# PSUM banks in a fused attention and routed-experts kernel: exps from a ring of four banks, maxima from a ring of two

**Profile.** How to read it: one execution, slowest core, us unless ns; L and a number is a source line. 1 busy time by engine, 2 the same in 40 slices (tenths; PEclk the granted TensorE clock), 3 DMA queues, 4 the chain that set the end, 5 groups by cost and what they waited for, 6 DMA issues and landing times.

```text
span 594.4 us, 11648 instructions
## 1 busy us (share of the span) xinstructions
PE 497.0 (84%) x3705; PEld 209.4 (35%) x3706; DVE 438.0 (74%) x1013; ACT 399.7 (67%) x879; POOL 262.4 (44%) x537
## 2 busy tenths in 40 slices
PE   3457998899989998998999899999998726999960
PEld 1311232223322322332233233222322316999960
DVE  7689988687878798788879888888980342776750
ACT  2304789578868886886888688777778404788860
POOL 6400513063565265446625553522414160377774
PEclk9656999999999999999999999999999956999995
DMA  6455217931161163116214411531100022122200
GB/s 157 103 170 187 57 55 237 277 91 39 62 184 42 38 195 77 49 40 196 57 37 130 123 48 49 184 81 38 55 2 1 2 64 51 46 69 55 64 33 15
DMA packets 48657, 51.35 MB, mean 86 GB/s; under 512 B 8174, under 2 KB 36305, under 8 KB 48604
## 3 DMA queue, kind: packets, MB, share of 16 engines
q1 hardware_dynamic: 45756, 46.19, 26.5%
q0 software_dynamic: 2272, 4.24, 2.1%
q10 hardware_dynamic: 576, 0.27, 0.2%
HBM read 28.64 MB, written 22.00 MB: 85 GB/s over the span
## 4 chain that ended last, share of the span: by engine, by line
PE 56%; DVE 13%; POOL 11%; issue 9%; ACT 6%; DMA 3%; SPq 1%; POOLq 0%; ACTq 0%; DVEq 0%
PE ps L1286 14%; PE ps L1248 8%; PE ps L1266 7%; DVE negm L739 7%; PE ps L1501 6%; PE ps L1510 5%; PE ps L1276 5%; POOL routed L581 4%; ACT probs L1062 4%; DVE negm L745 2%; PE ps L1374 2%; POOL parts L523 2%; DMA ks<-k_rows 2%; PE ps L1345 1%; PE ps L1323 1%
## 5 line engine op out<-in xcount | busy, mean ns | idle before, releaser
L739 DVE TENSOR_REDUCE negm<-ps 128x1 f32<-128x512 f32 x480 | 306.3, 683 | 63.8 <-PE ps L1248 62.8
L1062 ACT ACTIVATE probs<-ps 128x512 f32<-128x512 f32 x512 | 278.0, 597 | 84.3 <-PE ps L1276 84.3
L1248 PE MATMUL ps<-ks,qs 64*128 64x512 bf16 x512 | 185.5, 399 | 18.6 <-DMA ks<-k_rows 10.4
L1266 PE MATMUL ps<-qs,ks 64*128 64x512 bf16 x512 | 163.8, 386 | 16.9 <-ACT probs L1062 16.8
L1276 PE MATMUL ps<-q_low,k_low 64*128 64x512 bf16 x512 | 151.1, 381 | 0.0
L1286 PE MATMUL ps<-probs,vs 128*32 128x512 f32 x1024 | 137.2, 608 | 0.0
L1248 PEld LDWEIGHTS ps<-ks,qs 64*128 64x128 bf16 x512 | 46.7, 95 | 127.0 <-DVE negm L739 54.2
L542 POOL CAST negm_p<-negm 128x16 bf16<-128x16 f32 x32 | 6.3, 195 | 146.9 <-DVE negm L739 126.6
L1180 ACT ACTIVATE rest<-ps,probs 128x128 f32<-128x128 f32 x156 | 44.9, 384 | 13.0 <-PE ps L1501 12.8
L1266 PEld LDWEIGHTS ps<-qs,ks 64*128 64x128 bf16 x512 | 32.7, 94 | 50.9 <-ACT probs L1062 49.7
L1276 PEld LDWEIGHTS ps<-q_low,k_low 64*128 64x128 bf16 x512 | 42.6, 95 | 22.5 <-DMA q_low<-mrow 0.7
(11 more groups left out here) (178 smaller groups left out, 568.9 us busy)
## 6 DMA issues: line engine op xcount, KB each, us to landing
qs<-q_rows SPq DMA_DIRECT2D x64, 128.0 KB
ks<-k_rows SPq DMA_DIRECT2D x64, 128.0 KB
q_rows<-parts SPq DMA_DIRECT2D x14, 384.0 KB, 3.0
k_rows<-parts SPq DMA_DIRECT2D x14, 384.0 KB, 4.0
probs<-routed SPq DMA_DIRECT2D x39, 65.0 KB, 1.8
x_sb<-z SPq DMA_DIRECT2D x8, 256.0 KB, 5.4
w_sb<-w SPq DMA_DIRECT2D x1, 2048.0 KB, 9.2
q_rows<-parts SPq DMA_DIRECT2D x7, 256.0 KB, 3.6
```

The costliest lines, as they stand in the source:

```text
L739: V.tensor_reduce(negm[:, v % 2, i % 2, i // (2 * QB), i // 2 % QB:i // 2 % QB + 1], ps[:, max_bank(v, i), :], AX.X, ALU.max, negate=True) ...
L1062: A.activation(probs[:, GRP * (kc % 2) + head, :], ps[:, exp_bank(s, i), :], ACT.Exp, scale=SCALE)\
L1248: T.matmul(ps[:, bank, :], qs[r, g, j, P * qb:P * (qb + 1)], ks[r, g, j, :], start=True, stop=True).then_inc(sm["max_ok"], 1)
L1266: T.matmul(ps[:, exp_bank(s, i), :], ks[r, g, j, keys], qs[r, g, j, :], start=True, stop=False)
```

**Starting point.**

| quantity | value |
|---|---|
| median time of three runs | 597.99 us |
| profiled execution, its own time | 596.28 us |
| span of the profiled execution | 594.4 us |
| mean granted TensorE clock | 0.933 |
| TensorE matmul busy | 497.0 us (84%) |
| VectorE busy | 438.0 us (74%) |
| ScalarE busy | 399.7 us (67%) |
| maximum reductions (line 739) | 306.3 us busy, 63.8 us idle just before them |
| exps (line 1062) | 278.0 us busy, 84.3 us idle just before them |

**Task.**

```python
zn = (z - mu) / jnp.sqrt(var + 1e-05) * ln_w + ln_b
qkv = (zn @ W_qkv + b_qkv).reshape(b, n, 3, H, DH)
q = qkv[:, :, 0].transpose(0, 2, 1, 3)
k = qkv[:, :, 1].transpose(0, 2, 1, 3)
v = qkv[:, :, 2].transpose(0, 2, 1, 3)
scores = jnp.einsum('bhqd,bhkd->bhqk', q, k) * scale
attn = jax.nn.softmax(scores, axis=-1)
msa = jnp.einsum('bhqk,bhkd->bhqd', attn, v)
msa_cat = msa.transpose(0, 2, 1, 3).reshape(b, n, d)
out = msa_cat @ W_proj + b_proj
return z + out
...
x = _layernorm(x + attention(x, ...), axis=-1)
x = _layernorm(x + experts(x, ...), axis=-1)
```

**Modification.** One of the six banks is given from the maxima's ring to the exps' ring. Nothing but the two constants changes; the rings' bank numbers and TensorE's waits are worked out from them.

```diff
-EXP_BANKS, MAX_BANKS = 3, 3
+EXP_BANKS, MAX_BANKS = 4, 2
```

**Estimate beforehand.** No engine is full in the attention; TensorE's fixed order stops at banks not yet read. Bare slots +12 us, VectorE's extra work +2, gains in the last eight and late-ScalarE slots 3: +11, so 609 us, range 597 to 621.

**Effect.** Change in run time: +2.0%.

The changed kernel takes 609.49 us (median of four runs, 607.87 to 612.3) against 597.97 us before: a ratio of 1.0196 with a 95% interval of [1.0173, 1.022]. It is slower by 11.5 us. The profiled execution has a span of 608.3 us against 594.4 us, so 13.9 us are to be found in the trace (this execution's own time is 610.17 us against 596.28; the medians lie 11.5 us apart). Both traces hold 11,648 instructions, and the granted clock of TensorE is no lower (mean 0.943 against 0.933): no work was added, it waits more.

What follows compares the result with a forecast made beforehand.

Steps and rivals of the forecast that it cites:

- A bare slot grows by about 0.2 us: Attention slot without other work: third and fourth maxima wait for the first and second reductions; 2.84 us grows by about 0.2.
- The fourth exp bank wins nothing where there are maxima, and wins in the last eight slots: Removing the exp wait, about 0.5 us, wins nothing beside maxima; last eight slots and late-ScalarE slots gain 3 us together.
- About 60 bare slots at 0.2 us, 12 us: Of the attention's 128 slots, about 60 have no other stage's matmuls to cover the wait; 0.2 us each, 12 us.
- VectorE's other work adds 2 us: In some bare slots VectorE has other operations between its reductions, which adds an estimated 2 us in all.
- Other stages' matmuls cover the new wait: In some ten of a sequence's sixteen slots, matmuls between second and third maximum cover the new wait, as the old one.
- The rival that only the exps' waits would count (589 us): Reductions usually done when TensorE comes; a fifth of the exps' 45.3 us gained, 589 us; chance of over 0.2% faster 0.15.

**Why the prediction was right in its sum and wrong in several of its terms.**

The prediction was 609 us, 11 above the kernel before; measured were 609.49 us, 11.5 above. The main cause of the slowdown is the third maxima bank that is gone: a bank is asked for again before its reduction is over, and TensorE, which works in a fixed order, stands still with the scores and the value product behind it. Two changes show it. With the maxima's ring cut from three banks to two and the exps' ring left at three, the kernel took 613.12 us, 15 above the kernel before, with the same bare slots as the change. With the reductions cut from 0.68 to 0.42 us, the four and two banks took 585.5 us against 592.44 us with three and three, so that the exchange brought 6.9 us instead of costing 11.5. Over the attention TensorE's waits for a reduction rose from 88 to 203 while those of score matmuls for an exp fell from 63 to 6.

In what follows, a maximum is a matmul whose scores VectorE reduces. A slot is TensorE's fixed order for 128 keys: four maxima, two pairs of score matmuls and a value product. It is bare when no other stage's matmuls stand between its second and third maximum. The sums over slots are those of the two profiled executions, whose times (596.28 and 610.17 us) lie 13.9 us apart, 2.4 more than the medians.

- *A bare slot grows by about 0.2 us, since the third maximum waits for the first reduction and the fourth for the second, with the product about 2.07 us after the slot's start.* Right where VectorE has little but maxima: the product went at 2.08 us, and such slots grew from 2.83 to 3.08 us. Wrong in the slot that it was read from, which is one where VectorE starts the gate. There the second matmul of the second pair went 1.40 us after the slot's start (forecast 1.37), but the fourth maximum at 2.09 us (1.72) and the product at 2.41 us (2.07), and the slot grew by 0.57 us, from 2.83 to 3.40. The step that failed took the two reductions to follow each other at once. Two small gate operations lie between them. The same slot in the kernel after:

```profile
264.88 0.39 PE L1248 MATMUL ps<-ks,qs 64*128 64x512 bf16 x1
...
265.31 0.69 DVE L739 TENSOR_REDUCE negm<-ps 128x1 f32<-128x512 f32 x1 [1.45 <-PE ps L1248]
...
265.92 0.18 DVE L795 TENSOR_TENSOR logits<-ps,gb_sb 128x32 f32<-128x32 f32 x1
...
266.06 0.39 PE L1248 MATMUL ps<-ks,qs 64*128 64x512 bf16 x1 [0.35 <-DVE negm L739]
266.06 0.60 PE L1266 MATMUL ps<-qs,ks 64*128 64x512 bf16 x2
...
266.13 0.19 DVE L799 TENSOR_REDUCE top<-logits 128x4 f32<-128x32 f32 x1
266.24 0.68 DVE L739 TENSOR_REDUCE negm<-ps 128x1 f32<-128x512 f32 x1
...
266.97 0.39 PE L1248 MATMUL ps<-ks,qs 64*128 64x512 bf16 x1
...
267.29 0.64 PE L1286 MATMUL ps<-probs,vs 128*32 128x512 f32 x4
```

- *The fourth exp bank wins nothing where there are maxima, and wins in the last eight slots.* Right. Against two maxima banks with three exp banks it brought 3.6 us (613.12 to 609.49, though the intervals of the two ratios overlap), and in the trace the last slots alone fell by 4.2 us (24.8 to 20.6); the prediction had 3 us for these and others together.
- *About 60 bare slots at 0.2 us, 12 us.* The price was right, the count a little high. From the first product on there are 54 bare slots with maxima. In 41 of them VectorE has next to nothing else. One of the 41 waits for a load of keys and fell from 5.73 to 4.76 us, as the load ended at its own time; the other 40 grew by 8.0 us, 0.20 each.
- *VectorE's other work adds 2 us.* This term was mis-sized: the 13 bare slots with the residual's addition or the gate's first steps grew by 9.4 us, of which 2.6 are their share at 0.2 us each and 6.8 are the extra. The residual in the kernel before and in the kernel after:

```profile
229.35 0.39 PE L1248 MATMUL ps<-ks,qs 64*128 64x512 bf16 x1
...
230.38 0.68 DVE L767 TENSOR_TENSOR y_sb<-ps,x_sb 128x512 f32<-128x512 f32 x1
...
230.65 0.39 PE L1266 MATMUL ps<-qs,ks 64*128 64x512 bf16 x1 [0.26 <-ACT probs L1062]
...
230.98 0.68 DVE L739 TENSOR_REDUCE negm<-ps 128x1 f32<-128x512 f32 x1
```

```profile
236.73 0.39 PE L1248 MATMUL ps<-ks,qs 64*128 64x512 bf16 x1
...
237.15 0.69 DVE L739 TENSOR_REDUCE negm<-ps 128x1 f32<-128x512 f32 x1 [0.46 <-PE ps L1248]
...
237.76 0.68 DVE L767 TENSOR_TENSOR y_sb<-ps,x_sb 128x512 f32<-128x512 f32 x1
...
238.36 0.68 DVE L739 TENSOR_REDUCE negm<-ps 128x1 f32<-128x512 f32 x1
...
239.10 0.39 PE L1248 MATMUL ps<-ks,qs 64*128 64x512 bf16 x1 [0.38 <-DVE negm L739]
...
239.41 1.06 PE L1286 MATMUL ps<-probs,vs 128*32 128x512 f32 x8
```

  The residual's 0.68 us lies between the first and the second reduction. With two banks the fourth maximum waits for the second reduction, which the residual puts off by 0.60 us, and the slot went from 2.83 to 3.68 us. With three banks the fourth maximum needed only the first reduction, and the residual ran in the shade of the exp wait.
- *Other stages' matmuls cover the new wait.* Right for the 24 slots that compute the next q, k and v (83.9 us both before and after), and for the gate's transposes. Wrong for the slots with the transposes to tokens and channels, which grew by 3.0 us over 21 of them, 0.27 and 0.15 us in two of each three; in this stretch VectorE also normalises the attention output between its reductions. With short reductions the 3.0 us are gone. The slots with the ranks grew by 0.4 us.
- *Not in the prediction:* the slot with the projection became shorter, by 2.9 us over seven. TensorE waits there for the rows of maxima of a later unit, which come by way of GpSimd, and its length varies: 4.8 to 5.1 us before in all sequences but the last, 4.1 to 5.1 us after. I take it that this wait ended at its own time and swallowed part of the delay collected before it; no run tested that, and the seven took 27.8 to 34.1 us in the other kernels that were run, 27.8 in one that differs from the kernel after only in that most value products are cut into halves. The first product was 1.3 us later. Of this, 1.2 us is there before the rings divide the banks, while both kernels use all six alike (50.04 against 51.28 us), so the exchange is not its cause.

Added up in the trace, the loss in slots with maxima is 8.0 + 2.6 + 6.8 + 3.0 + 0.4 us, where the prediction had 12 + 2. Against it stand 4.2 us in the last slots, where it had 3, and the 3.9 us by which the projection's slots and the one with the load of keys became shorter, which it did not have; with the later first product this gives the 14.0 us. That the sum met the measured time within 0.5 us is in part luck: an effect of VectorE's other work that was much too small was made up for by slots that became shorter for a reason not thought of. The rival that only the exps' waits would count (589 us) failed because VectorE did not have its reductions done when TensorE came.

The Trainium skill, Perfetto Trace Analysis, section Optimization Strategy, says that the same gap repeated on the engine that should be full can mean too few buffers in SBUF or PSUM. The trace agrees: in the kernel after the gap ahead of the third maximum returns in every bare slot, with the bank's reader as its releaser. The same page, section Matmul Optimizations, says to see that all eight PSUM banks are used. Here a bank given to the exps instead of lying idle made about 3.6 us, and the same bank taken from the maxima and left idle cost 15 us, so the side that gets it matters more than that it is used.

**What to carry to other kernels.**

When two rings share the banks, a bank's worth is not the total of waits on its side: write down, for each wait in the fixed order, when it would end if the other one were gone. Here the wait for the exp and the new wait for the reduction end within 0.2 us of each other in the same place, so one could be lifted only by meeting the other. Count the time from one writing of a bank to the next (here 1.17 us) against the distance that the issue order leaves between the two, and add whatever the reader has to do in between, since in a shallow ring the writer inherits it. Look for such operations in each kind of slot, since the slot that a forecast is read from may not be a typical one. Moving the stalled matmul elsewhere in the order is not free either: see first what it would come between and what covers its wait now. With the maxima moved behind the scores and the product the kernel took 638.19 us, and with them spaced out between halves of the product 622.7 us.

**What the runs showed of the hardware.**

- A matmul on 64 rows that follows one on the other 64 rows starts within 0.01 us of it (70.11 and 71.28 us in the kernel after, with both score matmuls), and one pair of score matmuls follows another after 0.22 us (70.62 and 70.84 in the kernel with spaced maxima). From such a matmul to a value product (tiles of 128 by 32) it is 0.31 to 0.32 us (71.88 to 72.19 in the kernel after, 72.02 to 72.34 with spaced maxima). The Trainium skill, TensorEngine Tiling (Array Packing), section Key Properties, says that a change of the tiling mode drains TensorE, and that different tiles work in parallel. The trace agrees with the second; that the extra over 0.22 us is such a drain was not isolated.
- A value product cut into two halves of 256 columns, one behind the other, took as long as a whole one, within what the kernel's time shows (608.66 us against 609.49). With one 64-row matmul between the halves the product and that matmul took 1.46 us, where the product alone takes 1.00 (71.45 to 72.91 and 72.19 to 73.19).
- A matmul that waited for a VectorE reduction to free its bank started 0.06 us after the reduction's end, in each of 54 bare slots of the kernel after. The time from a maximum to the next one in the same bank came out as 1.17 to 1.18 us where VectorE was free when the first one was written, in the standing order and with the maxima moved behind the work; of this the reduction is 0.68 us. With the reduction at 0.42 us it was 0.91 us.
